# A vision tower on eight cores: loads in order of need on one queue, a 32x32 block transpose for the probabilities, and the solution laid out as tokens by channels

## What was changed

All early loads go on SyncE's queue: the image, the token weights as one load instead of two, then `early`, `row`, the near part of `att0` and `side`. The first expert layer's up weights go ahead of its down weights. The idle matmuls of the token stage come before the load instead of between its halves. In the first attention the values come out with keys on partitions, ScalarE puts them into `v_par` with zeros at the other parity of heads, VectorE transposes the probabilities in 32x32 blocks, and 24 products of 32x32 follow. In the second attention the decay matrix is made already transposed, the parity goes on r instead of k, one half of the mask copies comes right behind the solve, placement is by 32 partitions and gives 96 columns, ScalarE copies it out as `values`, and 24 products follow. Two masks (`own`, `below`) are made on GpSimd.

```diff
-WARM = dict(start=32, tok=8, ...
+WARM = dict(start=32, tok=14, ...
...
             sp.dma_start(xp, x_pack).then_inc(S["ld_x"], 16)
-            for h in range(2):
-                chunks = slice(PCH // 2 * h, PCH // 2 * (h + 1))
-                sp.dma_start(wtok[:, chunks], tok_w[:, chunks]).then_inc(S[f"ld_tok{h}"], 16)
-            for cols, landed in ((slice(0, NEAR), "ld_att0"), (slice(NEAR, NATT0), "ld_wo")):
-                for rows_ in (slice(0, HC), slice(HC, HC + LOW)):
-                    sp.dma_start(att0[rows_, cols], att0_pack[rows_, cols]).then_inc(S[landed], 16)
-            sp.dma_start(late[:], late_consts).then_inc(S["ld_late"], 16)
+            sp.dma_start(wtok, tok_w).then_inc(S["ld_tok"], 16)
+            sp.dma_start(early[:], early_consts).then_inc(S["ld_early"], 16)
+            sp.dma_start(row[:], rows.partition_broadcast(TOK)).then_inc(S["ld_row"], 16)
+            for rows_ in (slice(0, HC), slice(HC, HC + LOW)):
+                sp.dma_start(att0[rows_, 0:NEAR], att0_pack[rows_, 0:NEAR]).then_inc(S["ld_att0"], 16)
+            sp.dma_start(side[:], side_pack).then_inc(S["ld_side"], 16)
...
-            for p in range(EP):
-                first_weights(0, p)
+            first_weights(0, 0)
+            for rows_ in (slice(0, HC), slice(HC, HC + LOW)):
+                sp.dma_start(att0[rows_, NEAR:], att0_pack[rows_, NEAR:]).then_inc(S["ld_wo"], 16)
+            first_weights(0, 1)
+            sp.dma_start(late[:], late_consts).then_inc(S["ld_late"], 16)
+            first_weights(0, 2)
+            second_weights(0, 0)
+            first_weights(0, 3)
+            for p in range(1, EP):
                 second_weights(0, p)
...
+                pe.wait_ge(S["idle_set"], 1)
                 pe.wait_ge(S["xg_ready"], 1)
+                keep_warm(WARM["tok"], bank[7])
+                pe.wait_ge(S["ld_tok"], 16)
                 for ch in range(PCH):
-                    if ch == 0:
-                        pe.wait_ge(S["ld_tok0"], 16)
-                    if ch == PCH // 2:
-                        pe.wait_ge(S["idle_set"], 1)
-                        keep_warm(WARM["tok"], bank[7])
-                        pe.wait_ge(S["ld_tok1"], 16)
...
-                for j in range(4):
-                    for n in range(PAIRS):
-                        for ch in range(2):
-                            last = mm(quadrant_room(bank[7], j, n), first[0:rows_of[ch], 2, ch, 32 * n:32 * n + 32],
-                                      quadrant_heads(j, wt[0:rows_of[ch], ch, 2, :]), start=ch == 0, stop=ch == 1)
+                for hh in range(2):
+                    for ch in range(2):
+                        last = mm(bank[7][64 * hh:64 * hh + TOK, 0:HC], first[0:rows_of[ch], 2, ch, :],
+                                  wt[0:rows_of[ch], ch, 2, hh * HC:(hh + 1) * HC], start=ch == 0, stop=ch == 1)
                 last.then_inc(S["a0_v"], 1)
                 keep_warm(WARM["softmax"], bank[6])
-                pe.wait_ge(S["p_ready"], 1)
-                transpose_keys(prob, bank[1], bank[5]).then_inc(S["a0_pt"], 1)
-
-                pe.wait_ge(S["pt_ready"], 2)
-                for hh in range(2):
-                    for n in range(PAIRS):
-                        t = slice(64 * hh + 32 * n, 64 * hh + 32 * n + 32)
-                        mm(bank[2][0:64, t], vx4[:, n, hh].rearrange("p h k -> p (h k)"), pt4[:, t],
-                           start=True, stop=True)
-                        last = mm(bank[2][64:96, t], vx2[:, n, hh].rearrange("p h k -> p (h k)"), pt2[:, t],
-                                  start=True, stop=True)
+                pe.wait_ge(S["v_placed"], 1)
+                pe.wait_ge(S["p_turned"], 1)
+                for h in range(HH):
+                    g, par = h // 2, h % 2
+                    for hh in range(2):
+                        for n in range(PAIRS):
+                            keys = slice(64 * hh + 32 * n, 64 * hh + 32 * n + 32)
+                            out = psum[32 * g:32 * g + 32, CTX_BANKS, 0:32][:, 2 * hh + n]
+                            last = mm(out, v_par[keys, par, 2 * g:2 * g + 2, :].rearrange("p a k -> p (a k)"),
+                                      prob_t[keys, h, :], start=par == 0, stop=par == 1)
...
-                block_product(DECAY_BANKS, 0, rd[:, 0], kd[:, 0]).then_inc(S["a1_f"], 1)
-                block_product(DECAY_BANKS, 64, rd[:, 1], kd[:, 1]).then_inc(S["a1_b"], 1)
+                for d in range(2):
+                    last = block_product(DECAY_BANKS, 64 * d, kd[:, d], rd[:, d])
+                last.then_inc(S["a1_decay"], 1)
...
+                pe.wait_ge(S["norm_ready"], 1)
+                nc.tensor.transpose(bank[0][0:HC, 0:128], gb, c("ident")).then_inc(S["a1_gbt"], 1)
                 keep_warm(WARM["placed"], bank[2])
                 for i, to_image in enumerate(("to_even", "to_odd")):
                     pe.wait_ge(S["vals_ready"], i + 1)
-                    last = mm(bank[3][:, 0:RH * SYSP // 2], c(to_image), vals[:, i].rearrange("p m s k -> p (m s k)"),
-                              start=i == 0, stop=i == 1)
+                    by_pair = vals[:, i].rearrange("p (h a n) s k -> p a n h (s k)", h=HH, a=2)
+                    for hh in range(2):
+                        for n in range(PAIRS):
+                            t = slice(64 * hh + 32 * n, 64 * hh + 32 * n + 32)
+                            last = mm(bank[3][t, 0:HC].rearrange("p (h k) -> p h k", h=HH), c(to_image)[:, 0:32],
+                                      by_pair[:, hh, n], start=i == 0, stop=i == 1)
                 last.then_inc(S["place_mm"], 1)
+                keep_warm(WARM["vx1"], bank[2])
+
                 pe.wait_ge(S["amix_ready"], 1)
-                transpose_keys(amix, bank[7], bank[6]).then_inc(S["a1_at"], 1)
-                pe.wait_ge(S["norm_ready"], 1)
-                nc.tensor.transpose(bank[0][0:HC, 0:128], gb, c("ident")).then_inc(S["a1_gbt"], 1)
-                keep_warm(WARM["vx1"], bank[2])
-
-                pe.wait_ge(S["pt_ready"], 5)
-                for hh in range(2):
-                    for n in range(PAIRS):
-                        t = slice(64 * hh + 32 * n, 64 * hh + 32 * n + 32)
-                        of_pair = slice(HD * n, HD * n + HD)
-                        mm(bank[1][t, 0:64].rearrange("p (h k) -> p h k", h=4), pt4[:, t], placed4[:, hh, :, of_pair],
-                           start=True, stop=True)
-                        last = mm(bank[1][t, 64:96].rearrange("p (h k) -> p h k", h=2), pt2[:, t],
-                                  placed2[:, hh, :, of_pair], start=True, stop=True)
+                pe.wait_ge(S["values_ready"], 1)
+                for h in range(HH):
+                    for hh in range(2):
+                        for n in range(PAIRS):
+                            t = slice(64 * hh + 32 * n, 64 * hh + 32 * n + 32)
+                            last = mm(bank[1][t, HD * h:HD * h + HD], amix[t, h, :], values[t, h, :],
+                                      start=True, stop=True)
...
+                act.wait_ge(S["v_zero"], 1)
+                act.wait_ge(S["a0_v"], 1)
+                for par in range(2):
+                    by_parity = bank[7][:, 0:HC].rearrange("p (g a k) -> p g a k", a=2, k=HD)[:, :, par]
+                    ins = f(v_par[:, par].rearrange("p (g a) k -> p g a k", a=2)[:, :, par], by_parity, ACT.Copy)
+                ins.then_inc(S["v_placed"], 1)
                 preload(ACT.Sqrt)
-                act.wait_ge(S["a0_pt"], 1)
-                f(pt4[:], bank[1][:, 0:128], ACT.Copy).then_inc(S["pt_ready"], 1)
...
-                f(flat(rt), bank[5][0:HC, 0:2 * TOK], ACT.Copy).then_inc(S["r_ready"], 1)
+                act.wait_ge(S["parity_ready"], 1)
+                for par in range(2):
+                    ins = f(flat(rp[:, par]), bank[5][0:HC, 0:2 * TOK], ACT.Copy, scale=parity[:, par:par + 1])
+                ins.then_inc(S["r_ready"], 1)
...
+                act.wait_ge(S["place_mm"], 1)
+                f(flat(values), bank[3][:, 0:HC], ACT.Copy).then_inc(S["values_ready"], 1)
...
-            def early_loads():
-                act.dma_start(early[:], early_consts).then_inc(S["ld_early"], 16)
-                act.dma_start(row[:], rows.partition_broadcast(TOK)).then_inc(S["ld_row"], 16)
-                act.dma_start(side[:], side_pack).then_inc(S["ld_side"], 16)
...
-                dve.wait_ge(S["a0_v"], 1)
-                place_values(bank[7])
-                dve.wait_ge(S["a0_pt"], 1)
-                v.tensor_copy(pt2[:], bank[5][0:64, 0:128]).then_inc(S["pt_ready"], 1)
+                dve.wait_ge(S["p_ready"], 1)
+                v.transpose(prob_t[:].rearrange("p h k -> p (h k)"), flat(prob)).then_inc(S["p_turned"], 1)
...
                 solve()
...
+                dve.wait_ge(S["a1_decay"], 1)
+                choose_decay(0)
                 dve.wait_ge(S["a1_xt"], 1)
...
```

(109 more changed lines are left out.)

## The program it belongs to

```python
# per image 16 tokens of 192 channels; 12 heads of 16 channels
h0 = rms_norm(rms_norm(patches, g_in) @ W_proj.T + b_proj, g_out)
# first attention: q, k, v pass twice through their maps, low-rank terms added the first time
scores = einsum('bhqd,bhkd->bhqk', q, k) / 4 + gate * pos_bias
attn = softmax(scores)
h1 = layernorm(h0 + concat_heads(attn @ v) @ Wo.T + bo)     # folded with the next norm
h2 = experts_top2_of_8(h1)                                  # silu, 192 -> 768 -> 192
# second attention: mixed inputs r, k, v, g and a decay w per channel
P = eye(16) + exp(clip(gram_of_normalised_k * temp))        # one 16x16 system per image and head
v = solve(P, v)
y = (r * e^c) @ (k * e^-c).T, two directions by key <= query and key > query, times v
h3 = layernorm(h2 + (group_norm(y) * silu(g)) @ Wo)
out = experts_top2_of_8(h3)                                 # gelu, with biases
```

## The kernel as it stood

| what | value |
|---|---|
| time, median of 3 runs | 129.94 us (129.53 to 130.51) |
| time of the profiled execution | 130.63 us |
| its span, slowest core | 128.8 us (all cores 125.1 to 128.8) |
| TensorE busy | 105.5 us, 82% of the span |
| VectorE busy | 65.9 us, 51% |
| ScalarE busy | 42.7 us, 33% |
| chain that ended last | TensorE 67%, VectorE 20%, DMA 5%, ScalarE 3%, issue 2% |
| idle matmuls, line 366 | 319 in 26.0 us |
| moved by DMA | 24.76 MB, mean 192 GB/s |
| granted TensorE clock, slowest core | 1.00 from 0 to 26 us, 0.57 from 26 to 30, 0.50 from 76 to 84 |
| moved by the slowest core from 0 to 4 us, 4 to 7 us | 125 GB/s, 211 GB/s |

### Its profile

The page is one execution under the profiler, slowest core; times in us unless marked ns, Lnnn a source line. Parts: engine busy times, 40 slices in busy tenths (PEclk is TensorE's granted clock), DMA queues, the critical chain, the costliest instruction groups (busy, mean ns, idle before and its releaser), DMA issues.

```text
span 128.8 us, 2889 instructions; the slowest of 8 cores (125.1 to 128.8 us)
## 1 busy us (share of the span) xinstructions
PE 105.5 (82%) x1154; PEld 77.6 (60%) x1154; DVE 65.9 (51%) x289; ACT 42.7 (33%) x101; POOL 4.4 (3%) x14
## 2 busy tenths in 40 slices
PE   7379999899999989899998200297999999999950
PEld 7258798695456657688886100296667554565720
DVE  2601457060353257441741999998623247637641
ACT  2100826115431168245714012127511531113600
POOL 2000000011100000000000000001000210000000
PEclk9999999959999999999999955558999999999999
DMA  3999999999999996000031499999999100000000
GB/s 101 202 264 321 369 331 335 340 329 346 341 329 328 308 359 249 11 0 0 8 46 51 75 176 215 331 412 358 329 324 401 80 0 0 0 0 3 5 0 15
DMA packets 6501, 24.76 MB, mean 192 GB/s; under 512 B 2084, under 2 KB 3762, under 8 KB 4312
## 3 DMA queue, kind: packets, MB, share of 16 engines
q1 hardware_dynamic: 6120, 24.12, 59.3%
q10 hardware_dynamic: 368, 0.46, 1.2%
HBM read 24.38 MB, written 0.20 MB: 191 GB/s over the span
## 4 chain that ended last, share of the span: by engine, by line
PE 67%; DVE 20%; DMA 5%; ACT 3%; issue 2%; SPq 0%; DVEq 0%; ACTq 0%
PE psum L366 12%; PE psum L559 11%; PE psum L531 9%; DVE second_l L1228 6%; PE psum L525 5%; DVE second_l L1232 5%; DMA second_l<-tok_w 5%; PE psum L541 4%; PE psum L385 3%; PE psum L631 2%; PE psum L437 2%; DVE second_l L1252 1%; PE psum L614 1%; ACT hid L828 1%; DVE first_l L1068 1%
## 5 line engine op out<-in xcount | busy, mean ns | idle before, releaser
L366 PE MATMUL psum<-idle 128*64 128x128 bf16 x319 | 26.0, 244 | 10.2 <-DVE second_l L1228 10.2
L366 PEld LDWEIGHTS psum<-idle 128*64 128x64 bf16 x319 | 23.3, 127 | 12.2 <-DVE second_l L1228 10.4
L559 PE MATMUL psum<-second_l,hid_t 128*64 128x192 f32 x192 | 17.7, 329 | 0.5 <-DVE hid_t L1076 0.4
L768 ACT ACT_TABLE_LOAD x12 | 15.4, 1283 | 2.5 <-issue 2.3
L559 PEld LDWEIGHTS psum<-second_l,hid_t 128*64 128x64 f32 x192 | 13.4, 137 | 4.0 <-issue 2.5
L531 PE MATMUL psum<-first_l,xm 128*64 128x384 f32 x64 | 12.1, 499 | 0.0
L1076 DVE COPY hid_t<-psum 128x384 f32<-128x384 f32 x16 | 8.8, 552 | 5.6 <-PE psum L541 5.5
L1087 DVE SCALAR_TENSOR_TENSOR acc<-psum,gts,acc 128x192 f32<-128x192 f32 x16 | 6.6, 414 | 9.7 <-PE psum L559 9.6
L1228 DVE TENSOR_TENSOR second_l<-second_l 96x60 f32<-96x60 f32 (+13 forms) x61 | 11.6, 211 | 0.0
L828 ACT ACTIVATE hid<-first_l 128x384 f32<-128x384 f32 x8 | 4.2, 523 | 14.2 <-DVE first_l L1068 14.2
L531 PEld LDWEIGHTS psum<-first_l,xm 128*64 128x64 f32 x64 | 3.9, 136 | 7.7 <-issue 7.7
(11 more groups left out here) (226 smaller groups left out, 129.5 us busy)
## 6 DMA issues: line engine op xcount, KB each, us to landing
first_l<-w_l SPq DMA_DIRECT2D x8, 1152.0 KB, 22.3
second_l<-w_l SPq DMA_DIRECT2D x8, 1152.0 KB, 22.1
first_l<-b SPq DMA_DIRECT2D x4, 384.0 KB
att<-att_pack SPq DMA_DIRECT2D x1, 1478.0 KB, 36.9
second_l<-tok_w SPq DMA_DIRECT2D x2, 288.0 KB, 6.8
second_l<-att_pack SPq DMA_DIRECT2D x1, 439.5 KB
late<-late_consts SPq DMA_DIRECT2D x1, 368.0 KB, 9.1
second_l<-x_pack SPq DMA_DIRECT2D x1, 198.0 KB, 3.2
```

The source lines that it names most:

```text
L366: mm(bk[0:64, 384:512], idle[:, 0:64], idle[:], start=True, stop=True)
L559: last = mm(bank[6 + s % 2][64 * h:64 * h + TOK, 0:D], hid_t[:, m % 2, i, 64 * h:64 * h + 64], w[:, s % 2, 3 * h + i, :], start=i == 0, st ...
L768: f(unused[:, loaded[0]:loaded[0] + 1], idle[:, 0:1], func)
```

## Timing with the edit

Run time went down by 2.8%.

The changed kernel takes 126.27 us (median of 4 runs) against 129.74 us before (median of 4; the 129.94 that the prediction starts from is the median of the first three): ratio 0.9722, with a 95% interval of 0.9677 to 0.9766, so 3.5 us or 2.8% faster.

A forecast was written before the change was run, and what follows sets the result against it. The prediction took one long chain, 67% carried by TensorE, as the bound. Savings of 1.0, 1.5 and 1.3 us less 0.1 for a ScalarE copy sum to 3.7 us: 126.2 us, between 124.2 and 128.2 in 8 cases of 10.

The forecast's parts named there:

- Between these places the work is the same and loads arrive in time.: Outside the start and the two attention ends, work is unchanged and no load comes late; no time is assigned.
- End of the first attention: From probabilities to last context product: VectorE transpose 0.36 us and 24 small products replace TensorE transpose and copy; saves 1.5 us.
- End of the second attention: From placement of the solution to the next products: about 2.7 us instead of 3.96, saving 1.3 us.
- The mask copies: At the end of the second attention: mask copies cost 0.3 us, counted against the saving there.
- The added ScalarE copy ahead of the decay exponential: Before the decay exponential: one more ScalarE copy costs 0.1 us.
- Start: Token stage: one load lands at about 7 us, idle matmuls run while it is awaited; saving taken as 1.0 us.
- The other side: Expert products: TensorE idles longer, stays at half clock for 5 us, ends at 131.2 us; slower by over 1%: 0.03.

## Review

### Why the prediction was right, and where it was not

**The time.** 126.2 us was forecast and 126.27 measured. The main cause is what was named, two shorter stretches on the chain of TensorE and VectorE: 1.8 us at the end of the first attention and 1.6 us at the end of the second, 3.4 together, where 3.5 were measured. But they reach the end together only because the change also moves the up weights of the first expert layer ahead of the down weights. With both new layouts and that order alone the kernel took 125.53 us (ratio 0.9736, the whole change 0.9722); with both layouts and the old loads it took 129.89 us (0.9945), and with the whole change but the old order of weights 128.57 us (0.9928).

**"Between these places the work is the same and loads arrive in time."** True of the changed kernel, and it hides the step that the prediction missed. In the kernel before the last up weights already arrived just as they were needed: three of eight cores waited for them, by up to 1.5 us, and in the run with the second attention's layout alone, where this stage is the old one, six of eight, by up to 2.5 us. Shortening the first attention alone left the time where it was (ratio 0.9989), with 1.0 to 2.5 us of waiting on all eight cores. The slack of the load behind a stage wasn't looked up before the stage was shortened, and the new order was not given any price. By bytes the price can be read: two down loads of 1152 KB fewer stand ahead of the last up load, which at the 336 GB/s of that stretch is, by estimate, 7.0 us earlier; the traces have it 9.5 us earlier on core 0, at 30.36 instead of 39.88. The Trainium skill says in "DMA: Bandwidth & Descriptors", section "Queues, rings and completion order", that each DMA engine takes the descriptors of a queue in the order of its ring; the trace agrees, as the four up loads landed in the order in which they were issued, and the last, issued at 10.83 us behind six weight loads, at 39.88. What the order brings with neither layout was not run by itself: the one run that had it without them, at ratio 1.0075, carried the rest of the new start too.

**End of the first attention, 1.5 us.** Right in mechanism, a little low. The VectorE transpose took 0.38 us (0.36 forecast) and the 24 products 0.61 us (up to 0.74 allowed), so 1.8 us were saved. One reading was incomplete: the time between the probabilities and the old products was put down to a transpose and a copy, but its first 0.47 us were 14 idle matmuls that TensorE still had to finish. How much of the 1.8 us fewer idle matmuls would have brought in the old layout was not run.

**End of the second attention, 1.3 us.** Right in all terms but one: placement 0.54 us (0.6), copy 0.25 (0.3), products 0.58 (0.7), 0.8 given back by the gate's transpose, which waits for GpSimd and holds up the placement. The mask copies, priced at 0.3, cost nothing: one fell into the transpose of the solution, the other ran beside TensorE. 1.6 us were saved. The added ScalarE copy ahead of the decay exponential, priced at 0.1, cost nothing that shows (36.88 to 36.91 us by core for the stretch before, 36.86 to 36.89 after).

**Start, 1.0 us.** This term failed. The new loads and token stage alone gave a ratio of 1.0075 (0.9983 to 1.0167), and the change with them is no faster than without (0.9722 and 0.9736, intervals overlapping). The idle matmuls between the halves did leave the path, and in the trace the tokens' copy ends at 13.08 us (median of the cores) instead of 14.41, but on the latest core at 15.78 instead of 15.04. Two things are seen in the trace. The first token products start at 5.5 to 8.5 us by core, where before, with half the weights to wait for, it was 5.0 to 7.2, so part of what the idle matmuls gave was taken back at once. And `side` and `row`, which ScalarE's queue used to bring, now come seventh and fourth on SyncE's. VectorE waited for `side` on three cores, by up to 1.5 us and ahead of a copy that TensorE needed, and for `row` on four.

Behind such waits the clock was seen at half. The slowest core of the changed kernel's trace had its tokens' copy early, at 13.43 us, and then ran at half clock from 13.4 to 27.0 us: its first maps took 2.76 us instead of 1.50. The times of other runs point the same way: in four runs of the changed kernel, of 126.2 to 126.3 us, the slowest core's mean granted clock was 0.903 to 0.912, and in three of the kernel with both layouts, the new order and the old start, of 125.3 to 125.6 us, 0.918 to 0.930. That these half-clock stretches are what keeps the start's lead from the slowest core is argued from this; no run changed the clock's behaviour alone, and none changed the queue of `side` and `row` alone. The Trainium skill's "TensorE: Matmul & The Clock Gate", Part 1, has the clock at one of two levels and the lower one after idleness; the trace agrees with 0.50 and 1.00 in whole stretches (1.2 and 2.4 GHz), the lower here behind a wait.

**So the sum was right in part by luck.** The two layouts gave 3.4 us where 2.8 were forecast, the start about none where 1.0 was, and the 0.1 of the ScalarE copy did not come. The misses offset each other, and that the layouts' gain reached the end at all hung on the order of the weights, to which the forecast gave no price.

**The other side.** The strongest case against was a half clock for 5 us in the expert products, ending at 131.2 us. Half-clock stretches did come, but at the end of the token stage and in the first attention and not in the expert products. They cost the worst cores up to 5.0 us of their own time: on the slowest, 16.05 us passed from the tokens' copy to the first transpose of the experts, where 11.14 is the time at full clock. The profiled execution took 128.92 us; in the median one the time still came out 3.5 us lower.

### What to carry to other kernels

Before a stage is shortened, look at what the next one waits for when it comes earlier: a load that lands "in time" with no wait in the chain may have no slack at all, and then its gain is turned into an idle wait, here on five of eight cores with a lower clock behind it. Look at more than one core and one execution for this, since the old kernel's waits differed between them. Put the loads of one queue in the order of the times at which they are needed, counted in bytes ahead of each; here that took a few lines and was worth 2% once the stages in front were shorter. Where eight cores run and the slowest counts, judge a change of the start by the slowest core and its clock and not by the median.

### What the runs showed of the hardware

Small products of 32 rows and 32 columns, placed one after the other on different quarters of the array's rows, ran far closer together here than the larger ones: 48 instructions of 32x32 took 0.61 us with 32 columns and 0.58 with 16, 12 to 13 ns each, while the 16 instructions that the first of these replace (128x64 and 64x32) took 1.7 us, 106 ns each. Splitting the product by heads made it 2.8 times shorter. Tile size and placement changed together, so which of them gives it is not shown.

A wait of TensorE can be paid twice. With 2.9 us of waiting for weights on one core, the expert stage grew by 4.7 us (27.9 against 23.24), as the clock stood at 0.58 of full over the next 4 us. It is not always so: in the same execution three cores with waits of 0.7 to 1.3 us grew by 0.7 to 1.4 us at full clock, and in the run with the second attention's layout alone a core waited 2.5 us, kept its clock and lost 2.5 us.

In the first microseconds the record of the granted clock is no guide: the 14 idle matmuls of the changed kernel ran at 119 ns each (1.67 us) between 4.4 and 6.1 us on core 1 and at 67 ns each (0.94 us) from 4.2 us on core 0, both at a recorded clock of 1.00, and the same 14 took 0.94 us at 21.7 us on core 0.
